# Last pass of a fused MetaFormer kernel: chunks of 448 columns in place of 392, and outputs of the first half stored as they are finished

### Which function is being tuned?

```python
probs = softmax(xt @ w_router)
topk_p, topk_idx = top_k(probs, 4)
topk_w = topk_p / (sum(topk_p) + EPS)
gate = (xt @ w_gate).reshape(T, K, I)
up = (xt @ w_up).reshape(T, K, I)
basis = silu(gate) * up
mix = p / (sum(p) + EPS)          # p: squared amplitudes, per expert and basis
mixed = einsum('tek,tki->tei', mix[topk_idx], basis)
down = einsum('tei,ih->teh', mixed, w_down)
out = einsum('teh,te->th', down, topk_w * expert_scale[topk_idx]) + shared
```

### What does the change do?

The last pass takes chunks of 448 columns: 4 in each run over the first part (1792 columns) and 3 in each run over the rest (1344 columns). The very last run goes by the bounds of the output chunks instead: 168 columns, then three times 392. The sync engine fetches a first-half output's residual one run ahead, and stores each of the four first-half outputs in the run that finishes it; the residuals of the second half are fetched as soon as the buffer's store is done. The order of work within a chunk is as it was.

```diff
+    WC = TOK // 7
+    sgk = at("sgk", oW - 4352, [P, 2, WC], F32)
+    prod = at("prod", oW + 40768, [P, 2, WC], F32)
...
-    PC = HC * IT
+    WIDE = (4, 3)
+    PC = WIDE[0] * IT
+
+    LAST = [(WIDE[0] * WC, 5 * TC - WIDE[0] * WC)] + [(c * TC, TC) for c in range(HC + 1, NCH)]
+
+    def count(p, half, c, f):
+
+        return ((p - K * half) * WIDE[half] + K * WIDE[0] * half + c) * IT + f
+
+    def wide_columns(half, c):
+        return ds(c * WC + half * WIDE[0] * WC, WC), WC
+
+    def last_columns(c):
+        start, width = LAST[c]
+        return slice(start, start + width), width
...
         sync.wait_ge(acc_ready, IT + K * PC)
+        fetch(sync, 0)
         for c in range(HC):
-            fetch(sync, c)
+            if c + 1 < HC:
+                fetch(sync, c + 1)
             sync.wait_ge(k_split, (K + c + 1) * KSPLIT)
             load_basis(sync, c + 1)
+            leave(sync, c)
         for i in range(HC, K - 1):
+            sync.wait_ge(stored[i - HC], 16 * CT)
+            fetch(sync, i)
             sync.wait_ge(k_split, (K + i + 1) * KSPLIT)
             load_basis(sync, i + 1)
-        for c in range(HC, NCH):
-            leave(sync, c - HC)
-        for c in range(HC, NCH):
-            sync.wait_ge(stored[c - HC], 16 * CT)
-            fetch(sync, c)
+        sync.wait_ge(stored[HC - 1], 16 * CT)
+        fetch(sync, NCH - 1)
         for c in range(HC, NCH):
             leave(sync, c)
...
-        def chunk(p, half, par, c, out_chunk=None):
-            vh, vl = xparts(c + half * HC)
+        def chunk(p, half, par, c, span, out_chunk=None):
+            columns_at, n = span
...
-                three(banks[f][:, 0:TC], lambda t: kwh[par][:, 0, t, fs], lambda t: kwl[par][:, 0, t, fs], vh, vl, CT)
-                mm = three(banks[2 + f][:, 0:TC], lambda t: kwh[par][:, 1, t, fs], lambda t: kwl[par][:, 1, t, fs], vh, vl, CT)
+                for side in range(2):
+                    mm = three(banks[2 * side + f][:, 0:n], lambda t: kwh[par][:, side, t, fs], lambda t: kwl[par][:, side, t, fs],
+                               lambda t: xhi[:, t, columns_at], lambda t: xlo[:, t, columns_at], CT)
...
-            with pe.Fori(0, HC) as c:
-                chunk(p, half, par, c)
+            with pe.Fori(0, WIDE[half]) as c:
+                chunk(p, half, par, c, wide_columns(half, c))
...
         def last_run(p, par):
             for c in range(HC):
-                chunk(p, 1, par, c, HC + c - 1 if c >= 1 else None)
+                chunk(p, 1, par, c, last_columns(c), HC + c - 1 if c >= 1 else None)
             output_tensor(pe, NCH - 1)
...
-            with dve.Fori(0, HC // 2) as c:
-                chunk(p, half, c)
+            with dve.Fori(0, 2) as c:
+                chunk(p, half, c, wide_columns(half, c))
+            if half == 0:
+                dve.wait_ge(acc_zeroed, 3)
             if not isinstance(p, int):
                 split_basis(dve, p + 1, (k + 1) & (K - 1), 1 - par)
             else:
                 split_basis(dve, p + 1, k + 1, 1 - par)
-            with dve.Fori(0, HC // 2) as c:
-                chunk(p, half, c + HC // 2)
+            if half == 0:
+                with dve.Fori(2, WIDE[0]) as c:
+                    chunk(p, half, c, wide_columns(half, c))
+            else:
+                chunk(p, half, 2, wide_columns(half, 2))
```

More of the change, by code:

```diff
@@ L205, in metaformer_kernel @@
     kraw = at("kraw", oW - 12544, [P, 2, CT, I], F32)
-    sgk = at("sgk", oW - 4352, [P, 2, TC], F32)
-    prod = at("prod", oW + 40768, [P, 2, TC], F32)
+    WC = TOK // 7
+    sgk = at("sgk", oW - 4352, [P, 2, WC], F32)
+    prod = at("prod", oW + 40768, [P, 2, WC], F32)
+    assert oW + 40768 + 8 * WC <= oG and 8 * WC <= 4352
     wdh = at("wdh", oG + 32768, [P, IT, C], F32R)
@@ L1882, in basis_tensor @@
     def basis_tensor(pe):
-        def chunk(p, half, par, c, out_chunk=None):
-            vh, vl = xparts(c + half * HC)
+        def chunk(p, half, par, c, span, out_chunk=None):
+            columns_at, n = span
             pe.wait_ge(k_split, p * KSPLIT + KSPLIT)
             for f in range(IT):
-                m = (p * HC + c) * IT + f
+                m = count(p, half, c, f)
                 pe.wait_ge(acc_ready, m + 1)
                 fs = slice(f * P, (f + 1) * P)
-                three(banks[f][:, 0:TC], lambda t: kwh[par][:, 0, t, fs], lambda t: kwl[par][:, 0, t, fs], vh, vl, CT)
-                mm = three(banks[2 + f][:, 0:TC], lambda t: kwh[par][:, 1, t, fs], lambda t: kwl[par][:, 1, t, fs], vh, vl, CT)
+                for side in range(2):
+                    mm = three(banks[2 * side + f][:, 0:n], lambda t: kwh[par][:, side, t, fs], lambda t: kwl[par][:, side, t, fs],
+                               lambda t: xhi[:, t, columns_at], lambda t: xlo[:, t, columns_at], CT)
                 if f == 0:
@@ L1895, in chunk @@
                     pe.wait_ge(y_ready, NCH + 1)
-                    mm = nc.tensor.matmul(banks[4][:, 0:TC], mixcol(par), cst[:, ds(c * TC + half * HALF, TC)], start=True, stop=True)
+                    mm = nc.tensor.matmul(banks[4][:, 0:n], mixcol(par), cst[:, columns_at], start=True, stop=True)
                 mm.then_inc(gu_ready, 1)
@@ L1915, in basis_scalar, with chunk @@
     def basis_scalar(act):
[L1916 to L1922, removed]
+        def chunk(p, half, c, n):
+            for f in range(IT):
+                m = count(p, half, c, f)
+                act.wait_ge(gu_ready, m + 1)
+                act.wait_ge(acc_ready, m + 1)
+                nc.scalar.activation(sgk[:, f, 0:n], banks[f][:, 0:n], ACT.Silu).then_inc(k_silu, 1)
+        with act.Fori(0, K) as p:
+            with act.Fori(0, WIDE[0]) as c:
+                chunk(p, 0, c, WC)
+        with act.Fori(K, 2 * K - 1) as p:
+            with act.Fori(0, WIDE[1]) as c:
+                chunk(p, 1, c, WC)
+        for c in range(HC):
+            chunk(2 * K - 1, 1, c, last_columns(c)[1])
     def split_basis(dve, p, k, par):
@@ L1932, in basis_vector, with chunk @@
     def basis_vector(dve):
-        def chunk(p, half, c, out_chunk=None):
+        def chunk(p, half, c, span, out_chunk=None):
+            columns_at, n = span
             for f in range(IT):
@@ L1936, in chunk @@
                     output(out_chunk)
-                m = (p * HC + c) * IT + f
+                m = count(p, half, c, f)
                 dve.wait_ge(k_silu, m + 1)
-                nc.vector.tensor_tensor(prod[:, f, :], sgk[:, f, :], banks[2 + f][:, 0:TC], ALU.mult).then_inc(k_prod, 1)
+                nc.vector.tensor_tensor(prod[:, f, 0:n], sgk[:, f, 0:n], banks[2 + f][:, 0:n], ALU.mult).then_inc(k_prod, 1)
                 dve.wait_ge(k_prod, m + 1)
-                nc.vector.tensor_tensor(prod[:, f, :], prod[:, f, :], banks[4][:, 0:TC], ALU.mult).then_inc(k_scaled, 1)
+                nc.vector.tensor_tensor(prod[:, f, 0:n], prod[:, f, 0:n], banks[4][:, 0:n], ALU.mult).then_inc(k_scaled, 1)
                 dve.wait_ge(k_scaled, m + 1)
-                a = acc[:, f, ds(c * TC + half * HALF, TC)]
-                nc.vector.tensor_tensor(a, a, prod[:, f, :], ALU.add).then_inc(acc_ready, 1)
+                a = acc[:, f, columns_at]
+                nc.vector.tensor_tensor(a, a, prod[:, f, 0:n], ALU.add).then_inc(acc_ready, 1)
         def split_down():
@@ L1989, in last_run @@
             for c in range(HC):
-                chunk(p, 1, c, HC + c - 1 if c >= 1 else None)
-                dve.wait_ge(acc_ready, p * PC + (c + 2) * IT)
+                chunk(p, 1, c, last_columns(c), HC + c - 1 if c >= 1 else None)
+                dve.wait_ge(acc_ready, count(p, 1, c, 0) + 2 * IT)
                 split_acc(HC + c)
```

### Where does the old version spend its time?

One profiled execution on the slowest core, in us unless ns is written; L12 is line 12 of the kernel. 1 busy time (PEld: TensorE's weight loads), 2 busy tenths in 40 slices (PEclk: granted clock), 3 DMA queues, 4 the chain that ended last, 5 costly groups with the idle time before them and its releaser, 6 DMA issues.

```text
span 1733.7 us, 25619 instructions
## 1 busy us (share of the span) xinstructions
PE 1649.1 (95%) x9064; PEld 1579.9 (91%) x9064; DVE 1082.9 (62%) x1734; ACT 520.7 (30%) x788; POOL 250.2 (14%) x146
## 2 busy tenths in 40 slices
PE   4989889899999999999889999999999999999996
PEld 3777768799999999999879999999999999999996
DVE  4888988877777776566565655444544464554453
ACT  1233232334334343588635444211111111001110
POOL 1231322222222221000224231000000000000000
PEclk7767577999999999999989999999999999999998
DMA  7443231000000000100001010110100021000898
GB/s 173 113 95 112 60 103 38 6 1 1 0 0 0 0 0 25 37 25 12 1 1 38 19 37 19 62 60 24 48 24 24 24 86 61 25 25 25 66 124 57
DMA packets 111177, 71.63 MB, mean 41 GB/s; under 512 B 74212, under 2 KB 102806, under 8 KB 110998
## 3 DMA queue, kind: packets, MB, share of 16 engines
q1 hardware_dynamic: 106327, 70.87, 19.4%
q10 hardware_dynamic: 4800, 0.09, 0.2%
HBM read 56.70 MB, written 16.19 MB: 42 GB/s over the span
## 4 chain that ended last, share of the span: by engine, by line
PE 90%; DVE 4%; issue 4%; ACT 1%; POOL 1%; DMA 0%; ACTq 0%; DVEq 0%; POOLq 0%; SPq 0%
PE bank L1516 42%; PE bank L1158 10%; PE bank L1148 10%; PE bank L1338 8%; PE bank L800 4%; PE bank L1609 4%; PE bank L282 2%; PE bank L784 2%; PE bank L761 1%; PE bank L289 1%; PE bank L327 1%; PE bank L275 1%; PE bank L1896 1%; PE bank L1558 1%; DVE XN L339 1%
## 5 line engine op out<-in xcount | busy, mean ns | idle before, releaser
L1516 PE MATMUL bank<-xhi,kwl 128*128 (+1 forms) x1024 | 349.5, 341 | 0.0
L1516 PE MATMUL bank<-xhi,kwh 128*128 (+1 forms) x1024 | 348.3, 340 | 1.3 <-ACT cst L1626 1.3
L1516 PE MATMUL bank<-xlo,kwh 128*128 (+1 forms) x1024 | 348.6, 340 | 0.0
L1939 DVE TENSOR_TENSOR prod<-sgk,bank 128x392 f32<-128x392 f32 x128 | 72.0, 562 | 271.7 <-ACT sgk L1922 271.7
L1922 ACT ACTIVATE sgk<-bank 128x392 f32<-128x392 f32 x128 | 63.8, 499 | 528.4 <-PE bank L1896 272.8
L1516 PEld LDWEIGHTS bank<-xhi,kwh 128*128 128x128 f32 x1024 | 192.7, 188 | 1.4 <-issue 1.4
L1516 PEld LDWEIGHTS bank<-xlo,kwh 128*128 128x128 f32 x1024 | 192.5, 188 | 0.0
L1516 PEld LDWEIGHTS bank<-xhi,kwl 128*128 128x128 f32 x1024 | 192.2, 188 | 0.0
L1158 PE MATMUL bank<-HH,wq 128*128 128x392 f32 x512 | 184.4, 360 | 5.6 <-DVE HL L1224 5.6
L1158 PE MATMUL bank<-HL,wq 128*128 128x392 f32 x512 | 174.2, 340 | 0.0
L1148 PE MATMUL bank<-XH,wq 128*128 128x392 f32 x512 | 171.3, 342 | 1.4 <-ACT G L930 1.4
(11 more groups left out here) (215 smaller groups left out, 2850.5 us busy)
## 6 DMA issues: line engine op xcount, KB each, us to landing
cwraw<-in_L_conv_conv_w SPq DMA_DIRECT2D x16, 576.0 KB, 3.9
kraw<-in_L_ffn_w_gate SPq DMA_DIRECT2D x16, 512.0 KB, 3.6
kraw<-in_L_ffn_w_up SPq DMA_DIRECT2D x16, 512.0 KB, 4.6
y_d<-XC SPq DMA_DIRECT2D x8, 784.0 KB, 3.9
fin<-y_d SPq DMA_DIRECT2D x8, 784.0 KB, 8.6
out<-fin SPq DMA_DIRECT2D x32, 196.0 KB, 11.4
X<-in_x SPq DMA_DIRECT2D x12, 392.0 KB, 6.3
raw<-in_L_ffn_up_kernel SPq DMA_DIRECT2D x8, 512.0 KB, 5.4
```

What stands on the lines that cost most here:

```text
L1516: mm = nc.tensor.matmul(dst, w(t), v(t), start=t == 0 and k == 0, stop=t == n - 1 and k == 2)
L1939: nc.vector.tensor_tensor(prod[:, f, :], sgk[:, f, :], banks[2 + f][:, 0:TC], ALU.mult).then_inc(k_prod, 1)
```

### What were the times without the change?

| | before |
|---|---|
| time, median of 3 runs | 1735.7 us (1734.88 to 1736.33) |
| the profiled execution, its own time / its span | 1735.47 us / 1733.7 us |
| PE busy | 1649.1 us (95%) |
| PEld busy | 1579.9 us (91%) |
| DVE busy | 1082.9 us (62%) |
| ACT busy | 520.7 us (30%) |
| chain that ended last | PE 90%, DVE 4%, issue 4% |
| L1516 in that chain | 42% |

### What did the forecast say?

The prediction took TensorE's gapless matmuls to bound the last pass. From 1735.7 us it took off 16 us for wider matmuls and added 1 us for moved stores, giving 1721 us, range 1702 to 1738.

### Faster or slower?

About level: a run takes 0.13% less time than it did.

| | before | after |
|---|---|---|
| time, median of 22 runs | 1736.28 us (1734.30 to 1737.51) | 1733.66 us (1731.36 to 1735.54) |
| ratio | | 0.9987, 95% interval 0.9981 to 0.9993 |
| span of the profiled execution | 1733.7 us | 1730.6 us |

The change is faster by about 0.13%, 1.2 to 3.3 us by the interval. The forecast was 1721 us with a range of 1702 to 1738; the time lies inside the range, the gain is a sixth of what was forecast.

The account below looks back on a forecast made before the run.

Parts of the forecast that it names:

- The chunk of 168 columns: Narrow chunk of the last pass's very last run: its 48 basis matmuls counted at 178 ns each if matmuls have a floor.
- TensorE bounds the pass: Last pass: the chain of waits is TensorE's own matmuls without gaps, 49 in 8.73 us per chunk, 178 ns each.
- The price of 448 columns: Last pass's wide basis matmuls: taken near 196 ns each, a cost shared between floor and rate, gaining about 16 us.
- a floor per matmul: Last pass's basis matmuls: if 178 ns is a minimum per matmul, 448 columns take 188.8 ns; 32.5 us gained.
- a rate per column: Last pass's basis matmuls: if 178 ns scales with columns, 448 columns take 203.7 ns and nothing is gained.
- floor case: Last pass: 2544 matmuls at 188.8 ns and 192 at 178 ns, from 547 to 514.5 us, 32.5 us gained.
- The row of 49 scan matmuls: Profile row behind 188.8 ns: 47 to 48 spacings in 9.43 us less one duration of 0.35.
- The 15 ns: Basis matmuls of 392 columns at full clock: 178 ns taken against 163 expected, so something other than columns holds the spacing.
- the scan: Plain float32 matmuls of 224 columns, each product issued twice, 188.8 ns apart at full clock: 448 cycles and 2 ns.
- the case that it took: Last pass: a cost shared between floor per matmul and rate per column, near 196 ns for 448 columns, about 16 us gained.
- The moved stores: Sync engine's queue: stores ahead of basis loads, landing some 20 us into a 34 us run; 1 us charged for four runs.
- The case in which the kernel would end slower: Last pass: cost per column, and late basis loads stop VectorE 1 to 2 us in four storing runs: 1741 us; slower 0.14.

### Why was the prediction wrong?

The main cause of the small gain: in this pass a float32r matmul is paced by its moving columns, and little by the number of matmuls. At full clock 448 columns were spaced 202.4 ns where 392 were spaced 178.5, so a chunk that does 14.3% more work takes 13.4% longer. The 53 wide chunks took 53 x 9.92 = 525.8 us; the same columns in chunks of 392 would have been 53 x 8/7 x 8.745 = 529.7 us. That is 3.9 us gained. The chunk of 168 columns gave 1.9 us back (5.62 us where 3.75 would be in proportion). Net 2.0 us (3.9 less 1.9); the traces show the pass 2.46 us shorter (590.95 to 588.49 us). The other 0.4 us lie in the runs that finish first-half outputs: there 20 chunks of 392 took 8.78 us each before, 0.7 us more in all than at 8.745, and the output matmuls of four outputs took 0.3 us more after than before. Why is not shown.

- **TensorE bounds the pass**: right. The chain is its matmuls before and after.
- **The price of 448 columns, the step that failed**: the forecast put it at 196 ns, between a floor per matmul (188.8) and a rate per column (203.7), for 16 us of gain. With 178 ns for the other matmuls, as in its floor case, 196 gives 14 us. It measured 202.4. (The row of 49 scan matmuls behind the floor gives 189.2 ns by 48 spacings.) With the width varied from 280 to 512 columns in one kernel, the spacing went from 128.8 to 231.7 ns, 0.444 ns a column and only 4.5 ns a matmul. The 15 ns by which 392 columns exceeded their cycles were read as something that a wider matmul shares out, and most of it grows with the columns (at 392 columns about 11 ns of it, by this line).
- **Why the scan misled**: the price near the columns' cycles was taken from the scan of an earlier layer, whose plain float32 matmuls of 224 columns take 448 cycles and 189 ns. They read half as many columns in that time. A run with moving columns of other types and pitches (bytes from one column to the next) showed what that does: 448 bfloat16 columns side by side took 189.6 ns, the same at a pitch of 4 bytes 198.1, 448 float32r 202.3, and 448 float32r at a pitch of 8 bytes 396.7. Halving the weights' columns, leaving out accumulation and changing banks changed next to nothing (202.3 to 203.5 ns). So the time goes with the bytes that the moving columns span, and their fetch is the likely cause. It fits that at half the clock 392 columns took 327 ns, their cycles alone: at 0.83 ns a column the cycles take longer than the 0.444 ns of the fetch.
- The Trainium skill, page "TensorE: Matmul & The Clock Gate", section "Back-to-back issue gap", has a spacing of N / 2.4 + 2.5 ns at full clock for an isolated matmul. For bfloat16 side by side this case agrees (189.6 and 166.3 ns measured, 189.2 and 165.8 by the formula); for float32r the measured 202.4 ns decides.
- **The chunk of 168 columns**: the forecast counted its matmuls at 178 ns in the floor case and gave them no price of their own in the case that it took. They ran into a floor of 111 ns a matmul, which 224 columns show too (111.8). The weight load may be that floor: a load of 128 columns lasted 189 ns and one of 64 columns 135, which makes 0.84 ns a column and, as an estimate, 108 ns for 128. The Trainium skill, page "TensorE: Matmul & The Clock Gate", section "LDWEIGHTS (loading the stationary operand)", puts a load at its columns / 1.2 ns, as an estimate 107 ns for 128 columns; the 111 ns are near it, but the whole of a load lasted 189 ns here. No run took the load away from the narrow matmuls, so this is not shown.
- **The moved stores**: the forecast charged 1 us for basis loads that queue behind them. The loads took up to 12.2 us to land, yet VectorE asked for them over 4 us later than that and did not wait. The stall itself is real where runs are shorter: with the matmuls of two runs narrowed to 336 and 280 columns, such a load took 14.27 us to land and TensorE stood 7.1 us. What was missed is that the wide chunks need the moved stores. With the widths alone and the stores left behind the last basis load, the kernel took 1.0075 (1.0061 to 1.0089) of the time of before: the four late stores took about 44 us to issue, but between their start and the first output that needs the fetch behind them lay 45.0 us in place of 61.0, so the fetch came 13.1 us after VectorE wanted it. The runs over the second part are shorter now (3 chunks of 448 in place of 4 of 392), and so is the first chunk of the last run (168 columns). With the stores moved and 392 columns kept, the ratio was 0.9998 (0.9989 to 1.0007). So the stores bring no measurable gain by themselves and save the wide version from that wait.
- **The case in which the kernel would end slower** (a cost per column, and VectorE stopped 1 to 2 us in each storing run by late basis loads) was half right: the cost per column came nearly as it said (202.4 for 203.7 ns), the stall of VectorE did not come.

### What carries over to other kernels?

Before making matmuls wider to have fewer of them, find what the spacing does at two widths of the same data type at full clock; an excess over the cycles that is seen at one width alone can be a rate as well as a fixed cost. A row with another type, whose columns are read at another pace, does not settle it. When a run of work gets shorter, look at the transfers that were hidden behind it: stores that were in time before may be late after.

### What did the runs show of the hardware?

- Moving columns of float32r side by side are taken at 0.444 ns each plus 4.5 ns a matmul, from 280 to 512 columns at full clock; bfloat16 columns side by side at 2.4 GHz plus 3 ns a matmul (189.6 ns for 448, 166.3 for 392). At a pitch of 8 bytes a float32r column costs twice (396.7 ns for 448).
- The Trainium skill, page "SBUF — State Buffer", section "Door 1: The DMA port swizzle", has memory lines of 16 bytes and says that at least two accesses to a line are needed for full bandwidth. Here four 4-byte columns per line cost 202.3 ns and two per line 396.7, so the measured time went with the lines even at two accesses a line; the measurement decides.
- Basis matmuls of 168 and 224 float32r columns, each with its weight load, were both spaced 111 to 112 ns at full clock.
